# Last layer of a two-layer block: where its normalised rows are turned, scaled and rounded

## The diff under test

The layer norm of the early sequences moves into group 6, chunk 4 (`AT_EARLY`), and covers sequences 0 to 11; the last four are now done in the seam. In group 7 ACT normalises (chunks 0, 1 and 2, four sequences each: `act_xn4`, an activation with a scale and a shift per row), PE transposes each quarter in f32 (`pe_x4T`, eight 113x128 blocks, at the end of chunks 2, 3 and 4, in place of the `warm` products there), ACT copies it from PSUM to `x4T` (128x904, chunks 2, 3 and 4), and DVE takes one maximum per quarter over 128x904 (`dve_xmax`, after the scans of chunks 5, 6 and 7). The seam does the fourth quarter: DVE normalises two of its sequences and ACT two, PE turns them, DVE takes the maximum out of PSUM, ACT copies it and loads the silu table. When the scale is there the turned quarters are scaled and rounded in place (the first on DVE, the others on ACT), clipped and written to `xqT` as bf16 by DVE. Quarters 0 and 1 are clipped ahead of the tiles, quarters 2 and 3 in the tile loop, at tiles 2 and 8 (`QUANTISE_AT`). The bf16 transposes, their copies and their `warm` products go. `entry_ready` takes the place of two semaphores and also counts the shifts.

```diff
-WARM_START, WARM_CHUNK, WARM_GATE, WARM_NORM, WARM_SCALE, WARM_ROUND, WARM_TURN = 24, 6, 4, 26, 4, 12, 3
+WARM_START, WARM_CHUNK, WARM_GATE, WARM_NORM, WARM_SCALE, WARM_ROUND = 24, 6, 4, 14, 4, 14
+AT_EARLY = 4
+QUANTISE_AT = {2: 2, 8: 3}
-EARLY_SEQS, LAST_SEQS = slice(0, B - GB), slice(B - GB, B)
+EARLY_SEQS, LAST_SEQS = slice(0, B - FG), slice(B - FG, B)
...
+        def act_xn4(act, b):
+            act.activation(xn2[:, b, :], resid[:, b, :], ACT.Identity, bias=shift[:, b:b + 1], scale=rstd[:, b:b + 1]).then_inc(xn4_ready, 1)
+        def act_x4T(act, g):
+            act.wait_ge(x4T_ps, g + 1)
+            act.activation(x4T[:, g], ps[:, 0:KT, 0:4 * S], ACT.Copy).then_inc(x4T_ready, 1)
         def act_ffn(act):
+            act.wait_ge(entry_ready, 5)
+            for b in range(B - GB, B):
+                act_xn4(act, b)
+            act.wait_ge(xmax_ready, FG)
+            act_x4T(act, FG - 1)
+            act.preload_act_table_set("silu_and_others")
             act.wait_ge(fscale_ready, 1)
-            ...   (round_x and turn_x of four quarters)
+            act.wait_ge(x4T_ready, FG)
+            for g in range(1, FG):
+                act.activation(x4T[:, g], x4T[:, g], ACT.Identity, scale=xscale[:, 1:2], bias=round_at[:, 0:1]).then_inc(xround, 1)
             act.wait_ge(fscale_ready, 2)
             act.sem_inc(fup_ready, 2)
...
 # ACT step
-                    if not more and c == 3:
+                    if more and not turn_next and c == AT_EARLY:
                         act_rstd(act, 5, EARLY_SEQS, load=False)
+                    if not more:
+                        if c == 0:
+                            act.wait_ge(entry_ready, 4)
+                        if c < FG - 1:
+                            for b in range(4 * c, 4 * c + 4):
+                                act_xn4(act, b)
+                        if 2 <= c < FG + 1:
+                            act_x4T(act, c - 2)
...
 # DVE
         def dve_ffn(dve):
             dve.wait_ge(stats_done, 4 * B)
             dve_layernorm(dve, 6, LAST_SEQS)
-            for b in range(LAST_SEQS.start, B):
-                dve_xn4(dve, b)
-            dve.wait_ge(xmax_ready, B)
+            dve_shift(dve, LAST_SEQS)
+            for b in range(LAST_SEQS.start, B - GB):
+                dve.tensor_scalar(xn2[:, b, :], resid[:, b, :], mean[:, b:b + 1], rstd[:, b:b + 1],
+                                  ALU.subtract, ALU.mult).then_inc(xn4_dve, 1)
+            dve.wait_ge(x4T_ps, FG)
+            dve_xmax(dve, FG - 1, ps[:, 0:KT, 0:4 * S])
+            dve.wait_ge(xmax_ready, FG)
...
-            scales(0, lnt[:, 5, :], S, xscale)
+            scales(0, xmax, P, xscale)
             dve.sem_inc(fscale_ready, 1)
+            dve.wait_ge(x4T_ready, 1)
+            dve.tensor_scalar(x4T[:, 0], x4T[:, 0], xscale[:, 1:2], ROUND, ALU.mult, ALU.add).then_inc(xclip, 1)
...
+            def quantise(g):
+                if g > 0:
+                    dve.wait_ge(xround, g)
+                dve.tensor_scalar(x4T[:, g], x4T[:, g], ROUND - QMAX - 1.0, ROUND + QMAX, ALU.max, ALU.min).then_inc(xclip, 1)
+                dve.wait_ge(xclip, g + 2)
+                dve.tensor_scalar(xqT[:, :, g * 4 * S:(g + 1) * 4 * S], x4T[:, g], ROUND, None, ALU.subtract).then_inc(xq_ready, 1)
             dve.sem_inc(hid_even, 2)
+            quantise(0)
+            quantise(1)
...
                 if i + 4 < FG * FT:
                     product(i + 4)
+                if i in QUANTISE_AT:
+                    quantise(QUANTISE_AT[i])
...
 # DVE step
-                    if not more:
-                        if c == 3:
-                            dve.wait_ge(stats_done, 3 * B + EARLY_SEQS.stop)
-                            dve_layernorm(dve, 5, EARLY_SEQS)
-                        if c >= 4:
-                            for b in range(4 * (c - 4), min(4 * (c - 4) + 4, EARLY_SEQS.stop)):
-                                dve_xn4(dve, b)
+                    if more and not turn_next and c == AT_EARLY:
+                        dve.wait_ge(stats_done, 3 * B + EARLY_SEQS.stop)
+                        dve_layernorm(dve, 5, EARLY_SEQS)
+                        dve_shift(dve, EARLY_SEQS)
+                    if not more and c >= CHUNKS - FG + 1:
+                        turned = c - CHUNKS + FG - 1
+                        dve.wait_ge(x4T_ready, turned + 1)
+                        dve_xmax(dve, turned, x4T[:, turned])
...
 # PE
+        def pe_x4T(pe, g):
+            if g == FG - 1:
+                pe.wait_ge(xn4_dve, GB)
+                pe.wait_ge(xn4_ready, B - GB)
+            else:
+                pe.wait_ge(xn4_ready, 4 * g + 4)
+            if g > 0:
+                pe.wait_ge(x4T_ready, g)
+            for k in range(KT):
+                for r in range(4):
+                    last = pe.transpose(ps[:, k, r * S:(r + 1) * S], xn2[:, 4 * g + r, k * P:(k + 1) * P], ident[0:S, 0:S])
+            last.then_inc(x4T_ps, 1)
...
-            scales(0, S)
+            pe_x4T(pe, FG - 1)
+            scales(0, P)
             warm(pe, 6, WARM_ROUND)
-            ...   (bf16 transposes of four quarters, with warm products between)
+            pe.wait_ge(x4T_ready, FG)
             for i in range(FG * FT):
+                if m == 0:
+                    pe.wait_ge(xq_ready, g + 1)
...
 # PE step
                     if not more:
-                        warm(pe, 0, WARM_CHUNK)
+                        if c == 0:
+                            pe.wait_ge(softplus_ready, g + 1)
+                        if 2 <= c < FG + 1:
+                            pe_x4T(pe, c - 2)
+                        elif c < 2:
+                            warm(pe, 0, WARM_CHUNK)
+                        else:
+                            if c == FG + 1:
+                                pe.wait_ge(x4T_ready, FG - 1)
+                            warm(pe, 0, WARM_CHUNK)
```

More of the change, by code:

```diff
@@ L331, in build @@
         answer_f = [pl.take((D,), S) for _ in range(2)]
-        xqf = [pl.take((4, D), S) for _ in range(2)]
-        xqb = [pl.take((4 * D // 2,), S).bitcast(BF16).rearrange("p (b d) -> p b d", b=4) for _ in range(2)]
         xqT = pl.take((KT * T // 2,)).bitcast(BF16).rearrange("p (k t) -> p k t", k=KT)
@@ L336, in build @@
         hq = pl4.take((FT * T // 2,), FP).bitcast(BF16).rearrange("p (m t) -> p m t", m=FT)
+        x4T = pl4.take((FG, KT, 4 * S))
+        xmax = pl4.take((FG,))
         const_in, tok_in, txt_in, attn_in = sem("const_in"), sem("tok_in"), sem("txt_in"), sem("attn_in")
@@ L874, in act_ssm @@
             decays(0, 0, 0, first=True)
-            act.wait_ge(shift_ready, 1)
+            act.wait_ge(entry_ready, 1)
             step(0, 0, before=False)
@@ L1201, in dve_weights_down, with dve_shift, dve_xmax @@
             dve.tensor_scalar(raw_d, raw_d, ROUND, None, ALU.subtract).then_inc(wq_ready, 1)
-        def dve_xn4(dve, b):
-            dve.tensor_scalar(xn2[:, b, :], resid[:, b, :], mean[:, b:b + 1], rstd[:, b:b + 1],
-                              ALU.subtract, ALU.mult).then_inc(xn4_ready, 1)
-            dve.wait_ge(xn4_ready, b + 1)
-            dve.tensor_reduce(lnt[:, 5, b:b + 1], xn2[:, b, :], AX.X, ALU.max, apply_absolute_value=True).then_inc(xmax_ready, 1)
+        def dve_shift(dve, seqs):
+            dve.scalar_tensor_tensor(out=shift[:, seqs], in0=mean[:, seqs], scalar=-1.0, in1=rstd[:, seqs], op0=ALU.mult, op1=ALU.mult)\
+                .then_inc(entry_ready, 1)
+        def dve_xmax(dve, g, source):
+            dve.tensor_reduce(xmax[:, g:g + 1], source, AX.XY, ALU.max, apply_absolute_value=True).then_inc(xmax_ready, 1)
         def dve_ffn(dve):
@@ L1232, in dve_ffn @@
             dve.sem_inc(fscale_ready, 1)
-            for g in range(FG):
-                dve.wait_ge(xround, g + 1)
-                dve.tensor_scalar(xqf[g % 2], xqf[g % 2], ROUND - QMAX - 1.0, ROUND + QMAX, ALU.max, ALU.min).then_inc(xclip, 1)
-                dve.wait_ge(xclip, g + 1)
-                if g >= 2:
-                    dve.wait_ge(xqT_ps, KT * (g - 1))
-                dve.tensor_scalar(xqb[g % 2], xqf[g % 2], ROUND, None, ALU.subtract).then_inc(xq_ready, 1)
+            dve.wait_ge(xclip, 1)
+            def quantise(g):
[4 more added lines that the diff above has]
+                dve.tensor_scalar(xqT[:, :, g * 4 * S:(g + 1) * 4 * S], x4T[:, g], ROUND, None, ALU.subtract).then_inc(xq_ready, 1)
             dve.sem_inc(hid_even, 2)
+            quantise(0)
+            quantise(1)
             def product(i):
@@ L1385, in dve_ssm @@
             normalise(1)
-            dve.scalar_tensor_tensor(out=shift[:, :], in0=mean[:, :], scalar=-1.0, in1=rstd[:, :], op0=ALU.mult, op1=ALU.mult).then_inc(shift_ready, 1)
+            dve.scalar_tensor_tensor(out=shift[:, :], in0=mean[:, :], scalar=-1.0, in1=rstd[:, :], op0=ALU.mult, op1=ALU.mult).then_inc(entry_ready, 1)
             dve.wait_ge(wqT_ready, 2 + 2 * FT + FT // 2)
             for n in range(2):
```

(4 more changed lines are left out.)

31 lines of the change are left out of this document (2 added, 29 removed).

## The computation

```python
h = h + _L1_attn_ref(_layernorm(h), ...)      # convolution, 16-state scan over the rows, gate, projections
h = h + _L1_ffn_ref(_layernorm(h), ...)

def _L1_ffn_ref(x, clip_x, clip_down, w_gate, w_up, w_down):
    xq = _act_fake_quant(x, clip_x[0])        # one scale for ALL rows: sigmoid(clip) * max|x| / 127
    gate = einsum('bsh,ih->bsi', xq, _weight_fake_quant(w_gate))     # 704 hidden units
    up = einsum('bsh,ih->bsi', xq, _weight_fake_quant(w_up))
    h = _act_fake_quant(silu(gate) * up, clip_down[0])
    return einsum('bsi,hi->bsh', h, _weight_fake_quant(w_down))
```

## The kernel as it stood

| | us |
|---|---|
| median of three executions | 758.28 |
| the profiled execution | 760.95 |
| its span in the trace | 759.1 |
| first chunk of group 6 (L1337) starts at | 607.49 |
| first chunk of group 7 starts at | 635.78 |
| gate of group 7 (L1353) starts at | 685.53 |
| first gate product (L1759) starts at | 705.07 |
| greatest absolute values of the tiles (L1253) end at | 728.95 |
| last row of the trace's stretch of output adds (L494) ends at | 755.23 |

### Profiler output for the unedited kernel

One profiled execution on the slowest core, in us unless ns is written; L12 is line 12 of the kernel. 1 busy time (PEld: TensorE's weight loads), 2 busy tenths in 40 slices (PEclk: granted clock), 3 DMA queues, 4 the chain that ended last, 5 costly groups with the idle time before them and its releaser, 6 DMA issues. The chain is left out here.

```text
span 759.1 us, 12568 instructions
## 1 busy us (share of the span) xinstructions
PE 683.6 (90%) x4254; PEld 492.4 (65%) x4254; DVE 493.6 (65%) x895; ACT 365.0 (48%) x830; POOL 295.7 (39%) x249
## 2 busy tenths in 40 slices
PE   7899999998999998999996789899899897759985
PEld 5578888886566697999994566566567563324443
DVE  0666666666542214444226769999999999995786
ACT  0366666665311112222212666876876874113964
POOL 0011111120026013211111068888888888430426
PEclk9999999999999998999997789999999999879998
DMA  9900000001225046668624201211211211000003
GB/s 248 349 4 1 0 0 0 0 0 45 83 95 182 15 123 248 209 221 283 224 77 113 99 26 73 100 37 63 98 37 61 99 50 50 0 0 1 1 0 98
DMA packets 21003, 64.78 MB, mean 85 GB/s; under 512 B 4287, under 2 KB 12643, under 8 KB 16995
## 3 DMA queue, kind: packets, MB, share of 16 engines
q1 hardware_dynamic: 18851, 58.48, 22.7%
q0 software_dynamic: 2112, 5.77, 2.5%
HBM read 57.53 MB, written 6.70 MB: 85 GB/s over the span
## 5 line engine op out<-in xcount | busy, mean ns | idle before, releaser
L530 POOL TENSOR_TENSOR arena<-arena 128x904 f32<-128x904 f32 x64 | 125.0, 1953 | 43.2 <-DVE arena L1347 36.3
L1347 DVE TENSOR_TENSOR_SCAN arena<-ps,arena 128x452 f32<-128x452 f32 x128 | 133.6, 1086 | 7.0 <-ACT ps L834 2.1
L834 ACT ACTIVATE ps<-arena,sh_w 128x448 f32<-128x448 f32 x128 | 79.2, 631 | 76.0 <-DVE arena L1347 75.7
L1674 PE MATMUL ps<-work,arena 128*128 128x128 f32 x704 | 85.5, 281 | 3.6 <-DMA arena<-in_ex_w 3.6
L1674 PEld LDWEIGHTS ps<-work,arena 128*128 128x128 f32 x704 | 83.6, 197 | 4.5 <-ACT work L679 4.0
L605 ACT ACTIVATE work<-ps,work 113x113 f32<-113x113 f32 x256 | 66.8, 387 | 30.6 <-DVE work L966 30.6
L1337 DVE TENSOR_TENSOR arena<-arena,ps 128x904 f32<-128x904 f32 x64 | 69.0, 1079 | 11.9 <-PE ps L1841 11.7
L576 POOL DMA_INDIRECT answers_e<-work,slot_token x22 | 21.6, 981 | 126.4 <-DVE work L1137 120.0
L469 POOL TENSOR_TENSOR xT<-work 128x452 f32<-128x452 f32 x16 | 15.1, 943 | 138.8 <-DVE work L955 138.8
L1859 PE MATMUL ps<-arena,const 128*128 128x452 f32 x96 | 46.9, 614 | 18.3 <-POOL arena L530 18.3
L1854 PE MATMUL ps<-arena,const 128*128 128x452 f32 x80 | 39.9, 581 | 12.4 <-POOL arena L534 11.9
(11 more groups left out here) (267 smaller groups left out, 1362.5 us busy)
## 6 DMA issues: line engine op xcount, KB each, us to landing
arena<-in_ex_w SPq DMA_DIRECT2D x22, 1024.0 KB, 5.3
arena<-c_rows SPq DMA_DIRECT2D x8, 1808.0 KB, 6.4
arena<-in_ex_w SPq DMA_DIRECT2D x8, 512.0 KB, 7.5
rows_in<-xn SPq DMA_DIRECT2D x4, 448.0 KB
xn<-answers_e SPq DMA_DIRECT2D x4, 448.0 KB
out<-resid SPq DMA_DIRECT2D x8, 224.0 KB
arena<-in_patches SPq DMA_DIRECT2D x3, 576.0 KB, 6.7
sh_w<-in_sh_w SPq DMA_DIRECT2D x1, 1536.0 KB, 11.8
```

Of the source, the lines that this page charges most:

```text
L530: pool.tensor_tensor(read[kp], state[kp], c_all[par][:, 2 * c:2 * c + 2, :].unsqueeze(2).broadcast_to([P, 2, KT, N]), ALU.mult)\
L834: act.activation(decay_ps(n)[:, :, 1:], delta[par].rearrange("p k (b s) -> p (k b) s", b=GB)[:, :, 1:], ACT.Exp, scale=a_neg[:, 2 * c + n: ...
L1347: dve.tensor_tensor_scan(state[kp][:, n].rearrange("p k s -> p (k s)"), decay_ps(n).rearrange("p q s -> p (q s)"), drive[kp][:, n].rearran ...
L1674: last = pe.matmul(ps[:, bank, m * ETILE:(m + 1) * ETILE], held, xgT[par][:, k, :], start=k == 0, stop=k == KT - 1, skip_group_check=True)
```

## Measured

Change in run time: -1.1%.

The changed kernel takes 751.53 us in the median of 20 executions (747.08 to 759.78), the kernel before 758.65 in the median of 20 (754.71 to 763.17). The ratio is 0.9893, with a 95% interval of 0.9873 to 0.9913: about 8 us faster, where 9.1 were forecast. Two of the 20 executions of the changed kernel, 758.48 and 759.78 us, count as slow and are left out of the ratio. The profiled execution took 752.84 us, its span 750.8 against 759.1.

A forecast was written before the change was run, and what follows sets the result against it. The prediction took DVE as the limit in the last group and the tile loop, and a dependency chain in the seam. Seven terms summed to -9.1 us, giving a median of 749.1 us, with an 8-in-10 range of 743.5 to 754.8.

The forecast's parts named there:

- term 4: Seam, last layer norm to final reduction: the turn now lies before the maximum, +2.2 us (+1.9 to +3.3).
- term 5: Seam, scale to first product on DVE: 4.65 us instead of 10.95, -6.3 us (5.0 to 7.0 saved).
- term 6: Tile loop: clipping quarters 2 and 3 there adds to DVE, the limit, +4.5 us (2.6 to 7.2).
- term 7: Seam: PE's clock may fall while it waits, slowing fillers around the scale, +1.0 us (0 to +4).
- term 2: Early layer norm moved to group 6: some steps wait behind POOL, +0.9 us (-3.4 to +4.1).
- Term 1: Chunks 4 to 7 of group 7: 22.16 us become 11.6 on DVE, maxima included, -10.5 us.
- Term 3: Last reduce of group 7: shorter PE idleness keeps it from running slow, -0.9 us (-0.9 to 0).
- A: Rival: port shared with POOL decides, term 2 and term 6 at upper ends; -3.2 us, median 755.1; chance 0.15.
- B: Rival: layer norm fits between POOL's instructions, tile loop pays only 2.6, clock holds; -14.9 us, 743.4; chance 0.19.
- C: Rival: PE drops to its lower level in the seam and through the tiles; +2.8 us, about 761; chance 0.05.
- D: Rival: group 7 keeps a long chunk, `pe_x4T` and `act_x4T` waiting for each other; -2.5 us, 755.8; chance 0.04.

The follow-up runs named there:

- e1: Changed kernel with quarters 2 and 3 clipped ahead of the tile loop instead of at tiles 2 and 8; 746.07 us, ratio 0.9794 to the kernel before.
- e4: Changed kernel with the maxima of quarters 0 to 2 in group 7 reading only 8 columns of each half; chunk 4 to 7 took 12.40 us, one execution.
- e7: Changed kernel with POOL multiplying only the first 8 columns of each odd tile; tile loop 24.63 us instead of 27.24, one execution.
- e10: Changed kernel with the edits of e1 and e3 together; 745.92 us, ratio 0.9835 to the kernel before.
- e11: e10 with 9 more filler products on PE in chunk 7 of group 7; 744.04 us, ratio 0.9809 to the kernel before.
- e3: Changed kernel with 22 instead of 14 filler products ahead of the fourth quarter's turn in the seam; 747.75 us, ratio 0.9826 to the kernel before.
- e6: Changed kernel with the silu table loaded at the first silu instead of ahead; scale to first product 5.28 us against 4.66, one execution.
- e5: Changed kernel with the early layer norm behind chunk 6 of group 6 instead of chunk 4; 749.72 us, ratio 0.9866 to the kernel before.
- e9: Changed kernel with the twelve sequences of group 7's chunks 0 to 2 normalised on DVE instead of ACT; 761.15 us, ratio 1.0023 to the kernel before.

## Afterwards

### Why the prediction was right

Faster by 8.3 us of span where 9.1 were forecast, each term with its sign. In part the closeness is luck: the seven terms together were 2.4 us worse than forecast, and 1.6 us came from stages that were put at 0. And low stretches of PE cost this execution some 4.3 us (an estimate from the stages of executions without them: 1.5 in chunk 4, 0.7 in term 4, 1.2 in the scale, 0.5 in term 5, 0.4 in term 6), where 1.5 were set down for them, 1.0 in term 7 and 0.5 in term 2.

**Term 1** (-10.5, measured -9.2). The mechanism held: the chunks are 3.2 us plus 1.07 for a maximum, and in e1, where PE stayed at its full level, the stretch took 11.53 us, the forecast 11.6. The 1.5 us missing are a low stretch of PE in chunk 4, which held up `spread`, of which the prediction said "I find it served 2 us early or better". It priced the clock in the seam and behind the moved layer norm and not here, though the kernel before has low stretches in this group too, with all its fillers. Window of the kernel before:

```profile
662.00:663.00 1.00, 1.00 (x3) 0.41 (x2) 1.00 (x2) 0.00 (x0) 0.00 (x0) 0.50 0.00 0
```

There DVE was busy throughout and did not wait; the change took this cover away. That the missing fillers brought the level down is not shown: with the same instructions up to there it fell in chunk 4 in five traces (the changed kernel, e4, e7, e10, e11) and held in three (e1, e3, e6).

**Term 2** (+0.9, measured +0.7). The stall was 6.6 us for 6.2, and group 6 and 7 absorbed a little more. The sentence on the Trainium skill (SBUF — State Buffer, "SBUF: two separate sides") is borne out as far as these runs go: L914 and L916, tensor-tensor operations with both inputs in SBUF, took 0.90 and 1.93 us while POOL ran, and L926 1.24 in e5. The four waits add up to 0.73 + 1.76 + 0.89 + 0.87 = 4.25 us, and with the 2.4 of quiet work to the 6.6 measured; the upper end of 7.4 had counted all 5 us of POOL's work as waiting, though some of the small steps ran inside it. That upper end is +2.1 for the term (7.4 - 1.0 + 0.5 - 4.84), and not the +4.1 of the prediction; the sum would be 1.2 us worse by it, and not 3.2.

**Term 3** came out as computed, 0.9, with the reduce at 1.03 us behind 2.24 of idleness. That the shorter idleness was the reason is not shown. Timeline of e9, the last reduce:

```profile
678.86 1.87 PE L1882 MATMUL ps<-arena,const 128*128 128x452 f32 x2 [2.24 <-POOL arena L536]
```

The same 2.24 us, and the low level. **Term 5** came out at 6.3 by luck. Quarter 1 on DVE was to hold the first product until 4.6 us after the scale; DVE had it at 3.87. What held the product was ACT's silu behind a late first tile, since PE's filler ran partly at the low level: the first tile's products began 3.41 us after the scale, and 2.78 in e3. Without the low stretch the term is 6.8 (4.15 us in e3 and e9). e6 shows that the table load would lie on this chain. **Term 4** (+2.2) was +2.6, inside the bounds: the transposes ran at the low level; where they did not, the stage took 5.74, which is +1.9. **Term 7** (+1.0) was +1.2 in the scale. It is not a cost of the change in every execution: in e1 this stage took 1.85.

**Term 6** (+4.5, measured +5.3). e7 splits it: 2.6 are DVE's own work, the rest is POOL's doing. The four waits together were 2.3 us, half of the 4.6 that whole products would make, though the term had only 1.9 for them. The 0.4 left are about what PE's low stretches cost: DVE waited 1.14 us for the second silu, against 0.90 before the change, and 0.18 us for one late in the loop. In e3 and e9, with no low stretch ahead of the tiles, the loop took about 26.8 us.

The rivals: A is true as a mechanism and wrong in size, since POOL's gaps limit it; by its own terms it would have been -5.2 (1.2 and 2.7 more than -9.1), and not -3.2. B needed a layer norm that fits between POOL's instructions. C did not happen in its length: after the fall in the seam the level was back before the tiles, and it fell once more inside them, for some 3 of their 27 us (the row of 711.38), where DVE had a backlog that covered nearly all of it. D is out in its size, since chunks 4 to 7 are at most 4.7 us long here, but one piece of it did happen: the 1.49 us in chunk 4, where `spread` stood behind `pe_x4T`. 0.6 us between gate and layer norm were not forecast; they are the filler ahead of the projection, which ran at the low level before.

### What to carry to other kernels

Price an elementwise DVE step between SBUF and SBUF by what POOL runs at that moment, and not by its length: twelve such steps of 0.37 us cost 9.9 us more on DVE beside POOL's stream than on ACT, where these three chunks took 11.47 us against 11.14 in the kernel before. The reductions were not held: in the kernel before, L1207 at 658.43 took its usual 0.42 us while POOL's L530 ran from 658.17 to 660.19, and the L1204 behind it took 1.58 instead of 0.41. When work is pushed into a loop to be hidden, look first at which engine the loop waits for; two quarters quantised in the DVE-bound loop cost 4.9 us (26.8 in e3 and e9, against 21.98), and ahead of it 1.9 (an estimate: 28.0 for the two stages in e1, against 31.0 - 4.9 = 26.1 without them). Two placements that differ by 2 us in their own stage can come out even when a stall moves PE's low stretches.

### What was not expected of the hardware

PE's level fell or held in different executions although its instructions stood alike: chunk 4 to 7 of group 7 took 11.53 us in e1, 11.53 in e6 and 11.54 in e3, but 12.99 in the changed kernel, 12.91 in e7, 13.16 in e10 and 13.51 in e11; final reduction to scale took 1.85 or 3.00 and nothing between. Between group 6 and the first product, stages of the same instructions without a low stretch repeat to 0.02 us. Single executions of this kernel can therefore be compared there to 0.1 us, stage by stage and only at the same level of PE; as a whole they are good to some 5 us.
